# Combine stage of a gated cross-attention and mixture-of-experts block: three accumulators, fused first sums, and the last two operations moved from GpSimd to VectorE

## What was changed

The combine stage alone is rewritten. VectorE forms `acc = yin0 * weight + shared` in one operation for each tile (8 for a group), ScalarE weighs only the second row, and VectorE adds that to `acc` over the whole group. There are three buffers of `acc` and none of `first`. VectorE also does the last two operations of a group (`finish`), two groups late, and GpSimd does nothing in this stage. SyncE issues the stores as well as the loads. The loops are written out.

```
-        acc = sb("acc", [P, 2, GT, D])
-        first = sb("first", [P, 2, GT, D])
+        acc = sb("acc", [P, 3, GT, D])
...
         @block.sync
         def _(sp):
+            def load(g):
+                if g >= 2:
                     sp.wait_ge(acc_step, (g - 1) * A_STEPS)
                 for k in range(2):
+                    sp.dma_start(yin[:, g % 2, k], results[g * GW + k * TOK:g * GW + k * TOK + GW, :]
+                                 .rearrange("(t p) d -> p t d", p=P)).then_inc(y_in[g % 2], 16)
+
+            def store(g):
+                for i, (lo, hi) in enumerate(parts(g)):
+                    sp.wait_ge(res_step, g * 2 + 2 * i + 2)
+                    sp.dma_start(out_rows[g * GW + lo * P:g * GW + hi * P, :].rearrange("(t p) d -> p t d", p=P),
+                                 res[:, g % 2, lo:hi]).then_inc(stored[g % 2], 16)
+
+            load(0)
+            load(1)
+            for g in range(2, NGR):
+                load(g)
+                store(g - 2)
+            store(NGR - 2)
+            store(NGR - 1)
...
         @block.vector
         def _(ve):
+            def share(g, t):
+
                 if t == 0:
+                    ve.wait_ge(y_in[g % 2], (g // 2) * 32 + 32)
+                    if g >= 3:
+                        ve.wait_ge(scaled, (g - 2) * GT)
+                ve.scalar_tensor_tensor(out=acc[:, g % 3, t, :], in0=yin[:, g % 2, 0, t, :],
+                                        scalar=weight[:, g * GT + t, 0:1],
+                                        in1=shared[:, (g * GT + t) * D:(g * GT + t + 1) * D],
+                                        op0=ALU.mult, op1=ALU.add).then_inc(acc_step, 1)
+
+            def add_second(g):
+                ve.wait_ge(weighed, g * GT + GT)
+                ve.wait_ge(acc_step, g * A_STEPS + GT)
+                ve.tensor_tensor(acc[:, g % 3], acc[:, g % 3], second[:, g % 2], ALU.add).then_inc(acc_step, 1)
...
+            def finish(g):
+                for i, (lo, hi) in enumerate(parts(g)):
+                    ve.wait_ge(scaled, g * GT + hi)
+                    if g >= 2 and i == 0:
+                        ve.wait_ge(stored[g % 2], (g // 2) * 16)
+                    ve.tensor_tensor(res[:, g % 2, lo:hi], normed[:, g % 2, lo:hi],
+                                     ln_row[:, 0, :].unsqueeze(1).broadcast_to([P, hi - lo, D]),
+                                     ALU.mult).then_inc(res_step, 1)
+                    ve.wait_ge(res_step, g * 2 + 2 * i + 1)
+                    ve.tensor_tensor(res[:, g % 2, lo:hi], res[:, g % 2, lo:hi],
+                                     x_all[:, (g * GT + lo) * D:(g * GT + hi) * D].rearrange("p (t d) -> p t d", d=D),
+                                     ALU.add).then_inc(res_step, 1)
+
+            BEHIND = ((0, 1), (2, 3), (4, 5), (6, 7), (8, 9), (10, 11), (12,), (13,))
+            for g in range(NGR):
                 for t in range(GT):
+                    share(g, t)
+                    if g >= 1:
+                        for i in BEHIND[t]:
+                            norm(i, g - 1)
+                add_second(g)
+                if g >= 2:
+                    finish(g - 2)
+                for t in range(GT):
+                    stats(g, t)
             for i in range(N_STEPS):
+                norm(i, NGR - 1)
+            finish(NGR - 2)
+            finish(NGR - 1)
 
         @block.scalar
         def _(ac):
+            def weigh(g):
+                ac.wait_ge(y_in[g % 2], (g // 2) * 32 + 32)
+                if g >= 2:
+                    ac.wait_ge(acc_step, (g - 1) * A_STEPS)
+                for t in range(GT):
+                    ac.activation(second[:, g % 2, t, :], yin[:, g % 2, 1, t, :], ACT.Copy,
+                                  scale=weight[:, g * GT + t, 1:2]).then_inc(weighed, 1)
+
+            def scale(g):
                 ac.wait_ge(n_step, g * N_STEPS + N_STEPS)
+                if g >= 2:
                     ac.wait_ge(res_step, (g - 1) * 2)
                 for t in range(GT):
+                    ac.activation(normed[:, g % 2, t, :], acc[:, g % 3, t, :], ACT.Identity, bias=rr[:, g % 2, 1, t:t + 1],
+                                  scale=rr[:, g % 2, 0, t:t + 1]).then_inc(scaled, 1)
+
+            weigh(0)
+            weigh(1)
+            for g in range(NGR):
+                scale(g)
+                if g + 2 < NGR:
+                    weigh(g + 2)
```

More of the change, by code:

```diff
@@ L1307, in combine @@
         y_in = [sem(f"y_in{i}") for i in range(2)]
[L1308 to L1311, removed]
+        weighed, acc_step, stat_step, n_step, scaled, res_step = (
+            sem("c_" + n) for n in ("weighed", "acc_step", "stat_step", "n_step", "scaled", "res_step"))
         stored = [sem(f"stored{i}") for i in range(2)]
-        passed = sem("c_passed")
@@ L1314, in combine @@
         N_STEPS = 14
[L1315 to L1331, removed]
+        A_STEPS = GT + 1
@@ L1333, in combine, with parts @@
         block = ctx.enter_context(nc.Block())
+        def parts(g):
+            return [(0, GT)] if g < NGR - 1 else [(0, H), (H, GT)]
         @block.sync
         def _(sp):
-            def load(g, par, i):
-                if later(g):
+            def load(g):
+                if g >= 2:
                     sp.wait_ge(acc_step, (g - 1) * A_STEPS)
                 for k in range(2):
-                    sp.dma_start(yin[:, par, k], results[bass.ds(g * GW + k * TOK, GW), :]
-                                 .rearrange("(t p) d -> p t d", p=P)).then_inc(y_in[par], 16)
@@ L1343, in _ @@
-            groups(sp, load)
+                    sp.dma_start(yin[:, g % 2, k], results[g * GW + k * TOK:g * GW + k * TOK + GW, :]
[5 more added lines that the diff above has]
+                                 res[:, g % 2, lo:hi]).then_inc(stored[g % 2], 16)
@@ L1345, in _ @@
+            load(0)
[5 more added lines that the diff above has]
+            store(NGR - 1)
+            for i in range(2):
+                sp.wait_ge(stored[i], 8 * NGR + 16 * i)
         @block.vector
         def _(ve):
[L1347 to L1363, removed]
@@ L1365, in stats @@
-            def stats(g, par, t):
-                if t == 0:
-                    wait_apart(ve, acc_step, g * A_STEPS + A_STEPS)
-                ve.bn_stats(st[:, par, t, :], acc[:, par, t, :]).then_inc(stat_step, 1)
-            def norm(i, g, par):
+            def share(g, t):
+                if t == 0:
+                    ve.wait_ge(y_in[g % 2], (g // 2) * 32 + 32)
[5 more added lines that the diff above has]
+                                        op0=ALU.mult, op1=ALU.add).then_inc(acc_step, 1)
@@ new lines, in add_second, with stats, norm @@
+            def add_second(g):
+                ve.wait_ge(weighed, g * GT + GT)
+                ve.wait_ge(acc_step, g * A_STEPS + GT)
+                ve.tensor_tensor(acc[:, g % 3], acc[:, g % 3], second[:, g % 2], ALU.add).then_inc(acc_step, 1)
+            def stats(g, t):
+                if t == 0:
+                    ve.wait_ge(acc_step, g * A_STEPS + A_STEPS)
+                ve.bn_stats(st[:, g % 2, t, :], acc[:, g % 3, t, :]).then_inc(stat_step, 1)
+            def norm(i, g):
+                par = g % 2
@@ L1372, in norm @@
                 v, aa, bb = tmp[:, 0], tmp[:, 1], tmp[:, 2]
                 rs, sh = rr[:, par, 0], rr[:, par, 1]
+                if g + i > 0:
+                    ve.wait_ge(n_step, g * N_STEPS + i)
                 if i == 0:
-                    if later(g):
+                    if g >= 2:
                         ve.wait_ge(scaled, (g - 1) * GT)
-                    wait_apart(ve, stat_step, g * GT + GT)
+                    ve.wait_ge(stat_step, g * GT + GT)
                     for t in range(GT):
@@ L1379, in norm @@
                         ins = ve.bn_aggr(mv[:, t, :], st[:, par, t, :])
[L1380 to L1383, removed]
+                elif i == 1:
                     ins = ve.tensor_scalar(v, mv[:, :, 1], EPS, None, ALU.add)
@@ L1399, in norm @@
                 ins.then_inc(n_step, 1)
[L1402 to L1412, removed]
-                for t in range(GT):
[L1414 to L1417, removed]
@@ L1418, in _ @@
-            groups(ve, body)
-            for i in range(N_STEPS):
[L1420 to L1430, removed]
+            def finish(g):
[10 more added lines that the diff above has]
+                                     ALU.add).then_inc(res_step, 1)
@@ L1448, in scale @@
-            def scale(g, par):
+            def weigh(g):
[6 more added lines that the diff above has]
+            def scale(g):
                 ac.wait_ge(n_step, g * N_STEPS + N_STEPS)
-                if later(g):
+                if g >= 2:
@@ L1451, in scale @@
                     ac.wait_ge(res_step, (g - 1) * 2)
                 for t in range(GT):
[L1453 to L1483, removed]
-                                 ln_row[:, 0, :].unsqueeze(1).broadcast_to([P, n, D]), ALU.mult).then_inc(res_step, 1)
```

(9 more changed lines are left out.)

## What the kernel has to compute

```
moe = moe + combine[..., e:e + 1] * _expert_ffn(x, w1[e], b1[e], gate[e], w2[e], b2[e])   # for each e
shared = _expert_ffn(x, sw1, sb1, sgate, sw2, sb2) * jax.nn.sigmoid(shared_weight)
y = moe + shared
mu = jnp.mean(y, axis=-1, keepdims=True)
var = jnp.var(y, axis=-1, keepdims=True)
return (y - mu) * jax.lax.rsqrt(var + LN_EPS) * ln_g + ln_b
...
x = x + jnp.tanh(g_ffn[0]) * _L0_ffn_ref(_layernorm(x, axis=-1), ...)
```

## Where the time went without the edit

| | us |
|---|---|
| time, median of 3 runs | 957.23 |
| time, lowest and highest | 955.87, 958.8 |
| time of the profiled execution | 958.22 |
| span of the profiled execution | 956.4 |
| VectorE busy over the span | 758.4 (79%) |
| ScalarE busy over the span | 545.7 (57%) |
| GpSimd busy over the span | 549.8 (57%) |

### Its profile

How to read it: one execution, slowest core, us unless ns; L and a number is a source line. 1 busy time by engine, 2 the same in 40 slices (tenths; PEclk the granted TensorE clock), 3 DMA queues, 4 the chain that set the end, 5 groups by cost and what they waited for, 6 DMA issues and landing times. The chain is left out here.

```text
span 956.4 us, 26093 instructions
## 1 busy us (share of the span) xinstructions
PE 696.6 (73%) x7850; PEld 566.3 (59%) x7851; DVE 758.4 (79%) x2213; ACT 545.7 (57%) x1131; POOL 549.8 (57%) x454
## 2 busy tenths in 40 slices
PE   2879878877887778887773679999999999930000
PEld 1556555555655555555552568899999999930000
DVE  5698998999899998989985497666666666628996
ACT  2777667756675567756542333566666666625563
POOL 6455475767666675767553791256656565632445
PEclk9899999999999999989976798999999999975555
DMA  4211112221122202300111720122222222244532
GB/s 114 66 40 52 40 35 73 66 52 56 44 66 63 52 34 72 84 25 21 35 35 46 244 73 0 42 77 74 75 75 76 76 77 74 76 117 118 146 95 81
DMA packets 90403, 66.18 MB, mean 69 GB/s; under 512 B 17008, under 2 KB 79728, under 8 KB 90352
## 3 DMA queue, kind: packets, MB, share of 16 engines
q1 hardware_dynamic: 69152, 35.49, 14.7%
q0 software_dynamic: 8448, 17.45, 5.6%
q10 hardware_dynamic: 12752, 12.58, 4.0%
HBM read 38.21 MB, written 23.09 MB: 64 GB/s over the span
## 5 line engine op out<-in xcount | busy, mean ns | idle before, releaser
L1277 POOL DMA_INDIRECT expert_results<-y,dest x136 | 144.7, 1064 | 126.7 <-DVE y L1244 105.7
L834 POOL TENSOR_TENSOR prob<-prob,mx 128x1024 f32<-128x1024 f32 x64 | 121.6, 1900 | 145.9 <-DVE mx L536 145.9
L1099 ACT ACTIVATE hT<-bank,b1g_c,gate_c 128x256 f32<-128x256 f32 x272 | 138.7, 563 | 95.7 <-PE bank L76 89.0
L166 POOL DMA_INDIRECT expert_lists<-xn,slots x128 | 125.0, 977 | 58.2 <-issue 30.6
L366 PE MATMUL bank<-kbd,qg 128*64 128x256 f32 x1024 | 137.2, 409 | 4.6 <-DVE prob L529 2.1
L1041 PE MATMUL bank<-w,hT 128*128 x1088 | 135.1, 277 | 0.4 <-ACT hT L1099 0.3
L1041 PEld LDWEIGHTS bank<-w,hT 128*128 128x128 f32 x1088 | 127.0, 192 | 3.0 <-issue 1.4
L762 ACT ACTIVATE PT<-bank 128x512 f32<-128x512 f32 x128 | 69.0, 592 | 81.0 <-PE bank L377 81.0
L529 DVE TENSOR_TENSOR prob<-bank,mask 128x512 f32<-128x512 f32 x128 | 85.8, 672 | 17.6 <-PE bank L366 17.2
L366 PEld LDWEIGHTS bank<-kbd,qg 128*64 128x64 f32 x1024 | 71.4, 145 | 45.7 <-issue 17.2
L383 PE MATMUL bank<-w_att,aT 128*128 128x128 f32 x128 | 33.3, 345 | 86.9 <-DVE aT L522 61.6
(11 more groups left out here) (180 smaller groups left out, 1702.1 us busy)
## 6 DMA issues: line engine op xcount, KB each, us to landing
rows<-expert_lists SPq DMA_DIRECT2D x70, 130.0 KB, 2.2
yin<-expert_results SPq DMA_DIRECT2D x16, 512.0 KB, 5.4
x_all<-in_x SPq DMA_DIRECT2D x16, 256.0 KB, 2.9
ctx_in<-in_ctx SPq DMA_DIRECT2D x16, 256.0 KB, 3.2
pad_k<-in_mask_BxS_ik SPq DMA_DIRECT2D x16, 256.0 KB, 3.9
xn2T<-x2T ACTq DMA_DIRECT2D x16, 256.0 KB, 2.3
out<-res ACTq DMA_DIRECT2D x7, 512.0 KB, 3.2
expert_results<-y,dest POOLq DMA_INDIRECT x136
```

The source lines that it names most:

```text
L166: po.indirect_dma_start(lists[:, :], bass.IndirectOffsetOnAxis(ap=m.slots[:, par, t, k:k + 1], axis=0), m.xn2[:, par, t, :], None).then_in ...
L834: po.tensor_tensor(ps, ps, mx[:, u, :].unsqueeze(2).broadcast_to([P, H, S]), ALU.subtract).then_inc(subbed, 1)
L1099: ac.activation(hT[:, par, c, :], h_ps[par][c // 2][:, (c % 2) * SL:(c % 2 + 1) * SL], ACT.Gelu, bias=b1g_c[:, c, bass.ds(e, 1)], scale=ga ...
L1277: po.indirect_dma_start(results[:, :], bass.IndirectOffsetOnAxis(ap=dest[:, par, h, :], axis=0), y[:, par, h, :], None).then_inc(sent[par] ...
```

## Measured

The edit cost 1.6% of the run time.

| | before | after |
|---|---|---|
| time, median of 8 runs, us | 957.40 (955.87 to 959.96) | 972.36 (970.07 to 975.6) |
| ratio to before, 95% interval | | 1.0156 (1.0137 to 1.0176) |
| profiled execution: time, span, us | 958.22, 956.4 | 970.32, 968.5 |
| first VectorE operation of the combine stage, us | 857.29 | 855.54 |
| combine stage, from there to the end of the span, us | 99.1 | 113.0 |

The change made the kernel 1.6% slower. The combine stage is 13.9 us longer (113.0 - 99.1), while the stages ahead of it, which the diff does not touch, ended 1.75 us earlier in this execution.

A forecast was written before the change was run, and what follows sets the result against it. It took SyncE's late loads to bound the combine stage at about 15.4 us a group: start 857.3, group 7 landing 946.6, then 5.2, 2.5, 1.7, 3.3, 2.5, 3 and 3.2 to 968 us, between 961 and 975.

The forecast's parts named there:

- The contention with GpSimd ends: VectorE in the combine stage: with GpSimd idle, about 4 us of contention in each 11.2 us group goes.
- VectorE's work for a group, 9.4 us: Combine stage: fused sums with norm steps 3.9 us, second sum 1.25, two last operations 2.5, statistics 1.7; 11.2 before.
- The gain without the late load, "some 10 us": Combine stage: VectorE's group of 9.4 us against 11.2 would alone save some 10 us.
- The load goes out late and is not hidden: SyncE's queue: load g+1 waits behind store g-2 and finish(g-2); landing taken as 7.5 us, only 1.7 us statistics left.
- the strongest way to the other side: Combine-stage loads: landing overlaps its store wholly and takes under 5 us, so shorter VectorE work wins at 955 us.
- 5 for each as forecast: Combine-stage loads: each us by which the landing is shorter gives back 5 us.
- 15.4 us a group: Combine loop from group 3 on: landing, 3.9, 1.3, 2.6, then 7.5 for store and load; 11.2 before.
- The sum, 968: Whole kernel: first combine operation at 857.3, group 3 lands at 885, group 7 at 946.6, the rest ends at 968 us.

## Afterwards

### Why the prediction was right

The main cause of the measured slowdown is the order in SyncE's program: the load of group g+1 stands behind the store of group g-2, and that store waits for two operations that VectorE does late in iteration g. VectorE idled 30.7 us for landings ahead of groups 3 to 7. With SyncE's program alone reordered, each load ahead of the late stores, those waits were gone, the combine stage fell from 113.0 to 81.8 us, and the kernel took 945.67 us, 1.7% faster than before (ratio 0.9826, 0.9778 to 0.9875) where the change as written was 1.6% slower (972.36 us, ratio 1.0156). The same order put into the kernel before took that from 959.6 to 1009.4 us (one run).

Point by point:

- **The contention with GpSimd ends: right.** The sum into `acc` went from 3.33 to 1.23 us. In the kernel before with only the order of stores and loads changed, that sum took 3.39 us where it began 0.03 us behind GpSimd's operation and 1.22 where it began 0.06 us ahead. With the order mended and only the last two operations given back to GpSimd, the time rose from 945.67 to 955.86 us, and tiny VectorE operations ended only as GpSimd's did. The Trainium skill's page "SBUF — State Buffer", section "Who interferes with whom", says that a VectorE instruction with two SBUF inputs and a GpSimd instruction that reads SBUF block each other, one waiting until the other ends. The trace of before agrees: its 1.23 us sum, with two such inputs, took 3.33 beside GpSimd.
- **VectorE's work for a group, 9.4 us: near, as errors partly cancelled.** 9.6 us was measured without waits. The fused sums with the norm steps took 4.5 us (888.39 - 883.89) and not the 3.9 estimated; one fused sum is busy for 0.34 us. The second sum and the two last operations took 3.6 (892.00 - 888.39) and not 3.75, the statistics 1.6 and not 1.7.
- **The gain without the late load, "some 10 us": too small.** The stage was 17.3 us shorter with the order mended (99.1 - 81.8). The forecast counted 1.8 us for each group, and from the sum of group 2 to that of group 7 the stage was indeed 8.5 us shorter (56.4 - 47.9). But it was also 5.8 us shorter from the start of the sum of group 7 to the end, where in the kernel before that sum and two small steps took 3.39, 2.30 and 2.22 us beside GpSimd. And it was 3.0 us shorter up to the sum of group 2, where GpSimd was not yet at work: there VectorE of the kernel before had waited 5.5 us for ScalarE (3.13, 0.85 and 1.52), which weighed 12 tiles a group and now weighs 8.
- **The load goes out late and is not hidden: right.** Store and load took 7.5 to 8.2 us from the end of the last operation to the landing, 7.7 in the mean, where 7.5 was taken. A load issued at the same late moment but ahead of the store landed after 6.0 in the mean (one run, 968.72 us). So the strongest way to the other side, a landing under 5 us, was out of reach even with no store in front. The 1.7 us by which it came earlier gave back 8.4 us of idle time, 5 for each as forecast.
- **15.4 us a group: 15.8 measured** in the mean of four turns ((947.16 - 883.89) / 4). The terms of the forecast add up to 15.3 and not 15.4; the fused sums were 0.6 and the landing 0.2 too little, the other operations 0.3 too much.
- **The sum, 968: the span was 968.5, the median time 972.4.** The stage took 113.0 us where the sum has 110.7 (968 - 857.3), most of it in the four turns (1.7 us). That the span still came out within 0.5 us is luck: the stages ahead, which nothing had changed, ended 1.75 us earlier than in the trace of before. And the sum was laid along the span, while a time is about 2 us longer than its span (970.32 against 968.5, and 958.22 against 956.4 before), and the median of 8 runs lies 2 us above the profiled one.

On the start of a load, the Trainium skill's page "DMA: Bandwidth & Descriptors", section "Rules for kernel authors", says that a transfer should be issued early and its semaphore waited for late, so that its fixed cost overlaps the compute. The runs agree: the same transfers cost VectorE no wait from group 2 on when issued once their buffer was free, and 4.2 to 6.6 us a group when issued 1.1 to 1.5 us before VectorE was ready for them (909.20 - 908.10 with a store in front, 912.98 - 911.45 without).

### What to carry to other kernels

When stores move into the program that issues the loads, look at what each store waits for: a load behind it waits for the same thing, even if its own buffer has long been free (30.7 us of idle time on VectorE here). Put the next load ahead of any store that depends on late work, and compare, in the waits of the issuing queue, the time spent on the store's condition with that on the load's (91.7 against 5.8 us here). A change that does two things can hide a gain behind a loss: here the move off GpSimd was worth keeping (15.2 us of the combine stage, 97.0 - 81.8), and a few lines of order turned 1.6% slower into 1.7% faster.

### What the hardware showed that was not expected

A VectorE operation with one tensor input can be held up by GpSimd too. With the order mended and the last two operations on GpSimd, two TENSOR_SCALARs on 8 numbers for each partition took 1.64 and 2.30 us where each took 0.17 with GpSimd idle, and both ended within 0.03 us of GpSimd's operation, while eight BATCH_NORM_AGGREGATE operations ran in 0.64 us beside the same GpSimd operation, as they do without it. The Trainium skill's "SBUF — State Buffer", section "Who interferes with whom", says that `tensor_scalar` can, when its operands meet certain conditions, enter a mode that uses both ports and then contends with GpSimd. The durations agree with it; that these operations were in that mode, no run here shows. So a move of work to GpSimd is priced by what VectorE does next: in the kernel before it was a 1.23 us sum and a tiny TENSOR_TENSOR that waited, here two tiny TENSOR_SCALARs, and a group took 11.2 us in the one and 11.25 in the other.

In the meetings seen here, the one that began second waited, even when it began only hundredths of a microsecond later. In the kernel before with its stores moved ahead of its loads, the sum and GpSimd's operation met six times. Four times the sum began 0.02 to 0.03 us behind and took 3.39 us; twice it began 0.05 to 0.06 us ahead and took 1.22 and 1.23, and then GpSimd's operation took 3.36 and 3.37 instead of 2.34.

SyncE took 1.98 us to issue two loads right behind the store in the changed kernel, and 0.98 where the load went ahead of it. No run here shows why.
